# The inverse softmax sums of a pair of heads, taken in two steps one unit of scores apart

### What does this kernel compute?

```python
sim = jnp.einsum('bhwid,bhwjd->bhwij', bq, bk)
sim = jnp.where(mask, -jnp.finfo(sim.dtype).max, sim)
attn = jax.nn.softmax(sim, axis=-1)
out = jnp.einsum('bhwij,bhwjd->bhwid', attn, bv)
...
h = h @ w1 + b1
a, g = jnp.split(h, 2, axis=-1)
h = a * jax.nn.gelu(g, approximate=False)
x = x + h @ w2 + b2
```

### What was edited?

The two logarithms stay where they are, behind the exponential of the unit at position `sums_at` (0 in a pair of four units, 1 in a pair of five). The exponential that makes the inverse of them is issued one unit later, behind that unit's exponential, and VectorE's two multiplications one unit later too, ahead of that unit's mask. After the last pair of a tile all of it is issued together, as before.

```diff
@@ vector_unit
-        if pos == self.sums_at(i) + 1 and p > 0:
+        if pos == self.sums_at(i) + 2 and p > 0:
             self.vector_on(e, q, j, p - 1)
@@ scalar_part
         elif part == "e":
             self.scalar_sums(e, q, i, 3)
+            self.scalar_inverse(e, q, i, 3)
@@ scalar_unit
-        if spec[0] == "a" and spec[2] == self.sums_at(i) and spec[1] > 0:
+        if spec[0] == "a" and spec[1] > 0 and spec[2] == self.sums_at(i):
             self.scalar_sums(e, q, i, spec[1] - 1)
+        elif spec[0] == "a" and spec[1] > 0 and spec[2] == self.sums_at(i) + 1:
+            self.scalar_inverse(e, q, i, spec[1] - 1)
@@ scalar_sums, its last lines now a function of their own
+    def scalar_inverse(self, e, q, i, p):
+
+        S, j = self.S, i + 2
         q.wait_ge(S["rl"], (j, p, 1))
         e.activation(self.GR[:, 512:1024], self.GR[:, 0:512], AF.Exp, scale=np.float32(-1.0)).then_inc(
             S["rd"].sem, S["rd"].step((j, p)))
```

### Where does the old version spend its time?

How to read it: one execution, slowest core, us unless ns; L and a number is a source line. 1 busy time by engine, 2 the same in 40 slices (tenths; PEclk the granted TensorE clock), 3 DMA queues, 4 the chain that set the end, 5 groups by cost and what they waited for, 6 DMA issues and landing times.

```text
span 3127.0 us, 45177 instructions; the slowest of 8 cores (3096.5 to 3127.0 us)
## 1 busy us (share of the span) xinstructions
PE 2792.5 (89%) x14467; PEld 1268.6 (41%) x14752; DVE 1515.1 (48%) x2737; ACT 1123.3 (36%) x1543; POOL 504.4 (16%) x605
## 2 busy tenths in 40 slices
PE   3565798989989989899999999999999999999997
PEld 1222343434434344344444444443444444444443
DVE  3544435535455344464544444554647464545332
ACT  3444334344343533534323333424243333323110
POOL 2222211101111101121112121211212111211000
PEclk7767899999999999999999999999999999999999
DMA  9688985957759577388678777566765847564963
GB/s 181 127 176 148 223 208 158 251 162 194 227 145 277 136 206 229 112 251 207 204 217 218 207 201 216 168 220 180 234 204 185 242 152 225 168 218 137 289 190 112
DMA packets 213066, 609.89 MB, mean 195 GB/s; under 512 B 24267, under 2 KB 47391, under 8 KB 205798
## 3 DMA queue, kind: packets, MB, share of 16 engines
q10 hardware_dynamic: 103296, 269.24, 30.3%
q1 hardware_dynamic: 86326, 281.46, 26.8%
q0 software_dynamic: 23216, 56.29, 12.9%
HBM read 579.25 MB, written 123.84 MB: 225 GB/s over the span
## 4 chain that ended last, share of the span: by engine, by line
PE 73%; DVE 9%; DMA 6%; issue 5%; ACT 4%; POOL 1%; SPq 0%; ACTq 0%; DVEq 0%; POOLq 0%
PE ps L696 34%; PE ps L719 15%; PE ps L892 10%; PE ps L965 4%; PE ps L865 3%; PE ps L935 2%; ACT sb_PX L1465 2%; DVE sb_ST L1078 2%; DMA sb_W1R<-scr_w 1%; PE ps L807 1%; DMA sb_XL<-dx 1%; DVE sb_OT L1209 1%; DVE sb_XR L1247 1%; PE ps L984 1%; PE ps L953 1%
## 5 line engine op out<-in xcount | busy, mean ns | idle before, releaser
L696 PE MATMUL ps<-sb_H,sb_W1R 128*128 128x512 bf16 x5379 | 1259.0, 381 | 60.0 <-DMA sb_W1R<-scr_w 30.3
L696 PEld LDWEIGHTS ps<-sb_H,sb_W1R 128*128 128x128 bf16 x5504 | 535.1, 99 | 667.3 <-issue 78.4
L719 PE MATMUL ps<-sb_W2R,sb_U 128*128 128x512 bf16 (+1 forms) x2652 | 671.8, 388 | 37.8 <-DVE sb_XR L1247 29.4
L1355 ACT ACTIVATE sb_GR<-ps,sb_CP 128x512 f32<-128x512 f32 x352 | 242.0, 688 | 807.0 <-PE ps L696 713.7
L1465 ACT ACTIVATE sb_PX<-ps 128x1024 bf16<-128x1024 f32 (+1 forms) x372 | 366.7, 989 | 451.7 <-PE ps L935 398.5
L1071 DVE SCALAR_TENSOR_TENSOR sb_U<-ps,sb_CP,sb_GR 128x512 bf16<-128x512 f32 x352 | 259.3, 747 | 463.9 <-PE ps L696 463.8
L719 PEld LDWEIGHTS ps<-sb_W2R,sb_U 128*128 128x128 bf16 (+1 forms) x2728 | 255.7, 99 | 335.5 <-issue 91.1
L892 PE MATMUL ps<-sb_QKV,sb_HT 128*128 128x512 bf16 x1492 | 371.9, 391 | 7.4 <-DVE sb_OT L1209 4.3
L1683 POOL TENSOR_TENSOR sb_SS<-sb_SS,sb_NH 128x8 f32<-128x8 f32 x128 | 210.6, 1646 | 737.4 <-DVE sb_SS L1142 737.4
L1191 DVE TENSOR_TENSOR sb_PX<-sb_PX,sb_MASKS 128x256 bf16<-128x256 bf16 (+1 forms) x312 | 136.5, 440 | 356.3 <-ACT sb_PX L1465 352.7
L1664 POOL TENSOR_SCALAR sb_ST<-sb_ST 128x1 f32<-128x1 f32 x128 | 65.4, 511 | 1352.3 <-DVE sb_ST L1088 1352.3
(11 more groups left out here) (94 smaller groups left out, 1983.4 us busy)
## 6 DMA issues: line engine op xcount, KB each, us to landing
sb_W1R<-scr_w ACTq DMA_DIRECT2D x320, 512.0 KB, 6.1
sb_W2R<-scr_w ACTq DMA_DIRECT2D x312, 256.0 KB, 5.6
sb_QKV<-scr_qkv SPq DMA_DIRECT2D x48, 1024.0 KB, 11.5
sb_XL<-dx SPq DMA_DIRECT2D x96, 512.0 KB, 7.1
dxp<-sb_XL SPq DMA_DIRECT2D x64, 512.0 KB, 4.9
sb_XL<-dxp SPq DMA_DIRECT2D x128, 256.0 KB, 8.8
sb_XR<-dxp SPq DMA_DIRECT2D x64, 512.0 KB, 11.2
scr_w<-W POOLq DMA_DIRECT2D x40, 512.0 KB, 13.7
```

The lines of the kernel that those rows point to most:

```text
L696: mm = e.matmul(self.bank(b, 0, wide), self.W1R[:, col + dc * per:col + dc * per + wide], self.H2[:, dc * 512:(dc + 1) * 512], start=dc == ...
L719: mm = e.matmul(self.bank(k), self.U[0:rows, c * 512 + k * 128:c * 512 + (k + 1) * 128], self.W2R[0:rows, col:col + 512], start=c == 0, st ...
L1355: e.activation(self.GR[0:hi - lo, (s % 2) * 512:(s % 2 + 1) * 512], self.bank(b, lo, hi), AF.Gelu, bias=self.cp(f"b1g{l}_{s}", lo, hi)).th ...
```

### How long did it take before?

| what | value |
|---|---|
| time, median of 3 runs (range) | 3208.06 us (3126.17 to 3259.64) |
| profiled execution, its own time | 3128.49 us |
| its span on the slowest core | 3127.0 us |
| TensorE matmuls busy | 2792.5 us, 89% |
| VectorE busy | 1515.1 us, 48% |
| ScalarE busy | 1123.3 us, 36% |
| TensorE's share of the chain that ended last | 73% |
| inverse exponentials (L1506) | 64, each 0.63 us |
| VectorE idle before L1209, waiting for L1506 | 94.4 us, 37 times |
| ScalarE idle before L1503, waiting for L965 | 40.1 us, 18 times |

### Faster or slower?

New time over old: 1.0148, so slower.

The kernel with the change took 3177.63 us (median of 4 runs, 3174.61 to 3183.04), the kernel before on the same chip 3169.82 us (4 runs, 3126.17 to 3259.64). The runs of before fall into two groups, two near 3130 us and two above 3200 us in which the chip was disturbed; the ratio takes the undisturbed ones alone and is 1.0148, with a 95% interval of 1.0111 to 1.0184. The change makes the kernel about 46 us slower (1.48% of 3129, the median of the undisturbed runs). In the profiled executions the mean span of the eight cores went from 3111.0 to 3164.3 us, 53 us more, and their mean granted clock of TensorE from 0.956 to 0.948.

What follows compares the result with a forecast made beforehand. TensorE was taken to bound the kernel (busy 2,792.5 of 3,127.0 us). Value waits of +21 us less some 4 us of score waits saved gave +17 us, so 3225 us, with a range of 3145 to 3275 us.

Steps and rivals of the forecast that it cites:

- the sum: Over all handovers: +21 us of value waits, less some 4 us of score waits saved, so +17 us.
- the gain could not exceed 2%: TensorE's softmax waits are 66 us or 2.1% of the span; faster by over 2% got chance 0.03.
- the two waits of TensorE that the softmax makes: Second half of a step: scores waiting for exponentials, 40.2 us; values waiting for the multiplied output before, 25.9 us.
- the wait of the scores: Scores after the third unit wait 0.90 us; its exponential starting about 0.6 us earlier leaves about 0.3 us.
- the pair that the prediction read: Profiled pair where the multiplications began 1.3 us after the inverse's end, before the change.
- the score wait turns into a value wait: In the pair shown, the inverse ends some 1.3 us later; values begin at about 1793.9, as before.
- 0.5 us more of value wait for each of 42 handovers: Estimate between 0 and 1.1 us for the 42 of 48 handovers not hidden: +21 us.
- The bound of 1.1 us for one handover: Where VectorE is free at once and values now need no wait, they would lose up to 1.1 us.
- The handovers of the two steps with four units to a pair: Six of the 48 handovers, where a spare unit was said to hide the delay.
- no work would be added: Whole kernel: the change adds or removes no work.
- The strongest way to the other side: VectorE usually late, only the earlier exponential counts: 37 times about 0.6 us, 22 us faster, 3186 us; no separate chance.

### Why was the prediction right in direction and too small in size?

The prediction was 3225 us in a range of 3145 to 3275 us, with 0.92 for a difference within 2%; as a difference it forecast 17 us more. Measured were 3177.63 us and a ratio of 1.0148, about 46 us. The number in microseconds was built on the median of 3208.06 us, which became 3169.82 us with a fourth run of before; the forecast of the difference is what can be judged, and it was too small. That 3177.63 us lies inside the range is owed to the width of the range, which came from the scatter of the times before, and not to the sum.

**The main cause.** VectorE multiplies each pair of heads by its inverse softmax sums out of two PSUM banks, and the next pair's values overwrite these banks (a handover). The change ends the multiplications by the inverse later, while TensorE issues the values where it did. TensorE's wait there rose from 26.4 to 70.6 us on the mean of the cores, and behind these waits it ran longer at its lower clock, which is about half of the loss. With only ScalarE's exponential moved the kernel was 1.35% slower, with only VectorE's multiplications moved 1.99%, and with both moved but the waiting values issued one unit later it was 0.37% faster than the kernel before. (Later values without the change: ratio 1.0003.) The end of the multiplications against the place of the values is what matters, and neither engine's new order costs anything else that these runs can show.

**That the gain could not exceed 2%: not contradicted.** It rested on the two waits of TensorE that the softmax makes, 66 us together; the change gained nothing, and no version here went below 0.9963.

**That the wait of the scores, in the pair that the prediction read, would shrink from 0.90 to about 0.3 us: right** (0.30 us there). **Its sum was too small:** 4 us were booked as saved over all pairs, and 12.3 were (40.8 to 28.5 us).

**That the score wait turns into a value wait: right, and in the pair that was read right in time too.** The prediction said that in that pair, where VectorE came 1.3 us late to the multiplications, the values would begin when they did before, since that lateness would swallow the later inverse. On the same core the values with the change began 6.28 us after the second unit's scores, where they had begun 6.39 us after them. But few pairs are like it. At the first change of pair in step 9 VectorE was only 0.71 us late before, on all eight cores, and 0.10 us after; the inverse ended 1.10 us later, and the values began 0.5 us later. In steps 0 to 4 VectorE was often just 0.10 us late, and there the inverse ended 0.84 us later and the values began 0.84 us later, counted from the start of the logarithms. Lateness is no sure reserve either: in step 7 itself VectorE came late again on two of the eight cores. On one of these it came 1.75 us after the new end of the inverse, behind layer-norm work that had waited 1.08 us for a transfer, and the values waited 3.28 us.

**The term that was mis-sized: 0.5 us more of value wait for each of 42 handovers, 21 us in all.** The value waits rose by 44.2 us, and net of the score waits the two rose by 31.9 us where the sum had 17. The bound of 1.1 us for one handover was too low as well. In the dense steps 0 to 4 the values waited 0.2 us before and 1.64 us after, 1.44 us more, at 7 of the 15 handovers of core 3: 0.84 us because the multiplications end later, the rest because TensorE comes to the values earlier, after score waits that had shrunk, from 1.50 to 0.91 us at most of these. In the last six steps the wait went from 0.80 to 1.64 us at the first change of pair, stayed at nothing at the second, and went from about nothing to 1.14 us at the third. The handovers of the two steps with four units to a pair had been counted as hidden. In the first of them, ahead of all feed-forward work, they were not: the values of the three handovers waited 1.2 to 1.8 us more each. In the second, one of the three waited 1.20 us on core 3.

**The term that was missing: the clock.** TensorE was idle 30 us more over the whole span, and 50 us more of its time passed at the lower of its two clocks, which is another 25 us. The sum priced a microsecond of waiting as a microsecond. Here it was nearly two: in the second halves of the steps 20.7 us more of idle time came with 36.8 us more at the lower clock, and eight output matmuls behind a value wait of 1.64 us took 3.54 us instead of 1.89. The clock followed the two waits together in every kernel (mean value and score waits added, and clock: 67 us and 0.956 before, 99 and 0.948 with the change, 92 and 0.949 with only the inverse late, 109 and 0.945 with only the multiplications late, 58 and 0.956 with the change and later values, 60 and 0.955 with later values alone). With the change and later values both engines keep their new order and the clock is back, so the lower clock is put down to the waits. The Trainium skill, in the page "TensorE: Matmul & The Clock Gate", section "What's actually happening", says that the gate knows only two levels and sets them by how busy the engine has been; the trace agrees, with 1.00 and 0.51 in neighbouring stretches.

**That no work would be added: right.** Busy time of ScalarE and VectorE is the same (1123.3 and 1122.0, 1515.1 and 1515.2 us). The Trainium skill, "ScalarE: Activation LUTs", section "Table sets: the hidden batching unit", says that one set of tables holds the exponential and the logarithm; the trace agrees, with table loads of 1.28 us only where ScalarE goes between these and Gelu (two in a step), in both kernels, and none between logarithm and exponential.

**The strongest way to the other side** was a gain of 22 us from the earlier exponential alone, if VectorE were usually as late as in the pair that was read. That exponential did come earlier, 0.35 us at the first change of pair in step 9, but VectorE was usually less late, and the values took the gain back. What remains open is the 7 us by which the first halves of the steps grew, where no attention stands: most of it is time at the lower clock, and no run takes it apart.

### What carries over to other kernels?

Before an operation is put off to clear the way for another, look up who waits for it and how much room there is: where the reader already waits for it (0.2 us in steps 0 to 4) there is none, and the delay is passed on in full (0.84 us of 0.84). A later producer needs a later consumer in the same edit, and the next resource in the row (here the four buffers that the values free) then sets how much of it comes out as gain. Price the idle time of TensorE at more than its length (nearly twice here) where the engine's work is otherwise dense, and read the granted clock stage by stage, since that part of the loss stands in no list of waits.

### What did the runs show of the hardware?

The granted clock of TensorE fell to the lower level after much less than a long stop: two waits of 0.30 and 1.64 us with 0.40 us of work between them. The lower level was seen from about a microsecond after the engine was busy again, and lasted some 3.4 us though it stayed busy. With waits of 0.63 and 0.80 us at the same place in the kernel before, the output matmuls behind them ran at full speed (eight in 1.89 us).

The same wait did not always bring the lower clock. In the second halves of steps 8 to 13, on all eight cores, the values waited 1.64 us at 48 first changes of pair with the change. Behind 30 of them the eight output matmuls took over 2.2 us and part of the next 6 us was at the lower level; behind the other 18 all stayed at full speed. Behind the 48 waits of 1.14 us at the third change of pair, and behind the 48 of 0.80 us in the kernel before, it stayed at full speed every time.
